# Two interleaved layers and a mixture of experts: steps of single slots instead of frames

**Profile.** How to read it: one execution, slowest core, us unless ns; L and a number is a source line. 1 busy time by engine, 2 the same in 40 slices (tenths; PEclk the granted TensorE clock), 3 DMA queues, 4 the chain that set the end, 5 groups by cost and what they waited for, 6 DMA issues and landing times.

```text
span 1931.2 us, 30744 instructions
## 1 busy us (share of the span) xinstructions
PE 1444.5 (75%) x9750; PEld 1068.8 (55%) x9750; DVE 1203.1 (62%) x3809; ACT 883.7 (46%) x2662; POOL 898.3 (47%) x1320
## 2 busy tenths in 40 slices
PE   5888876999576777778888947765888885767665
PEld 3555555888444545556777825543776763444343
DVE  2233331111249888857556349998778787999994
ACT  3555563544355564545545415633444443344431
POOL 3455555222446655564434246645444444444543
PEclk8778787999878878889999978886998986787777
DMA  5000006777100000234443610003543410000000
GB/s 198 9 9 14 11 9 205 244 242 260 57 9 17 17 1 19 95 107 153 137 166 127 223 35 3 9 11 123 173 160 126 164 36 28 11 5 10 9 3 5
DMA packets 56931, 156.60 MB, mean 81 GB/s; under 512 B 14946, under 2 KB 36052, under 8 KB 43604
## 3 DMA queue, kind: packets, MB, share of 16 engines
q1 hardware_dynamic: 53700, 147.30, 23.0%
q0 software_dynamic: 3072, 7.34, 1.2%
HBM read 140.20 MB, written 14.42 MB: 80 GB/s over the span
## 4 chain that ended last, share of the span: by engine, by line
PE 36%; DVE 27%; issue 11%; POOL 11%; ACT 9%; POOLq 2%; DVEq 2%; DMA 1%; ACTq 0%
DVE rest L1022 12%; PE mb L650 9%; PE mb L657 9%; DVE tops L1030 7%; PE sc L501 5%; POOL etile L853 4%; PE mb L559 3%; PE tb L510 3%; PE mb L524 2%; POOL rden L860 2%; PE mb L631 2%; DVE tops L1003 2%; ACT etile L694 2%; ACT etile L697 1%; POOL tile_rows L909 1%
## 5 line engine op out<-in xcount | busy, mean ns | idle before, releaser
L870 POOL TENSOR_TENSOR etile<-etile,rest 128x375 f32<-128x375 f32 x224 | 215.3, 983 | 387.3 <-DVE rest L1022 387.1
L853 POOL TENSOR_TENSOR etile<-etile,rden 128x375 f32<-128x375 f32 x448 | 354.8, 813 | 38.6 <-issue 7.9
L1022 DVE MATCH_REPLACE8 rest<-tops,rest 128x375 f32<-128x375 f32 x672 | 354.8, 533 | 0.5 <-issue 0.5
L510 PE MATMUL tb<-ident,etile 128*125 128x128 f32 x1344 | 270.9, 331 | 104.4 <-POOL etile L853 102.7
L510 PEld LDWEIGHTS tb<-ident,etile 128*125 128x125 f32 x1344 | 216.1, 223 | 219.1 <-issue 206.2
L1030 DVE MAX8 tops<-rest 128x8 f32<-128x375 f32 x672 | 333.1, 537 | 0.0
L717 ACT ACTIVATE pT<-tb 125x384 f32<-125x384 f32 x448 | 214.8, 501 | 233.9 <-PE tb L510 232.0
L1000 DVE TENSOR_REDUCE top<-sc 128x2 f32<-128x750 f32 x112 | 104.4, 932 | 311.1 <-PE sc L501 310.9
L697 ACT ACTIVATE etile<-sc,negm 128x375 f32<-128x375 f32 x224 | 130.0, 581 | 199.2 <-POOL negm L848 199.0
L501 PE MATMUL sc<-kT,qt 64*128 64x375 f32 (+1 forms) x384 | 126.3, 609 | 101.1 <-ACT etile L694 56.9
L650 PEld LDWEIGHTS mb<-xT,w 128*128 128x128 f32 x1600 | 193.1, 198 | 12.4 <-ACT xnT L756 3.4
(11 more groups left out here) (167 smaller groups left out, 2260.1 us busy)
## 6 DMA issues: line engine op xcount, KB each, us to landing
w<-in_w SPq DMA_DIRECT2D x100, 1024.0 KB, 5.1
ctxT<-in_ctxT SPq DMA_DIRECT2D x32, 375.0 KB, 3.0
b<-in_b SPq DMA_DIRECT2D x50, 128.0 KB, 4.4
xrow<-tile_rows SPq DMA_DIRECT2D x50, 128.0 KB, 4.2
tile_out<-yrow SPq DMA_DIRECT2D x50, 128.0 KB, 5.1
tile_rows<-w SPq DMA_DIRECT2D x3, 768.0 KB, 13.2
out_x<-out_row SPq DMA_DIRECT2D x16, 112.0 KB, 1.9
X<-in_x SPq DMA_DIRECT2D x1, 1680.0 KB, 10.4
```

The source lines that it names most:

```text
L510: mm = pe.transpose(tb[k][0:KCH, t * P:(t + 1) * P], etile[layer][g % RING][:, t * KCH:(t + 1) * KCH], ident[:])
L853: pool.tensor_tensor(e[:], e[:], rden[layer][:, s:s + 1].broadcast_to([P, KEYS]), ALU.mult)\
L870: pool.tensor_tensor(e[:], e[:], rest[(g + i) % RESTS][:], ALU.subtract)
L1022: ins = dve.match_replace(z[:], top[:, 8 * r:8 * r + 8], z[:] if r else e[:], 0.0)
```

**Timings so far.**

| what | value |
| --- | --- |
| median of 3 runs | 1931.24 us (1931.17 to 1932.63) |
| the profiled execution's own time | 1933.07 us |
| its span in the profile | 1931.2 us |
| TensorE matmuls busy | 1444.5 us (75%) |
| TensorE weight loads busy | 1068.8 us (55%) |
| VectorE busy | 1203.1 us (62%) |
| ScalarE busy | 883.7 us (46%) |
| GpSimd busy | 898.3 us (47%) |
| granted TensorE clock, mean | 0.84 |

**Computes.**

```python
x = x + tanh(g_xattn[0]) * attend(layernorm(x), ctx)                    # softmax over 375 keys
x = x + tanh(g_ffn[0])   * experts(layernorm(x))                        # top 2 of 8, hidden 1024, relu
x = x + tanh(g_xattn[1]) * attend_top32(layernorm(x), ctx)              # softmax over the 32 largest of 375
x = x + tanh(g_ffn[1])   * small_experts(layernorm(x))                  # top 4 of 16, hidden 64, relu
# attend_top32
scores = einsum('bhsd,bhnd->bhsn', Q, K) / sqrt(16)
topk_scores, topk_indices = top_k(scores, 32)
weights = softmax(topk_scores)
context = einsum('bhsk,bhskd->bhsd', weights, take(V, topk_indices))
```

**Change tried.** Frames are replaced by steps of one slot. A step holds at most one slot of layer 1, one of layer 0, one unit of expert work and one event; the two layers no longer have to be at the same slot. A unit is D of tile t, U0 and U1 of tile t+1, and R of tile t+2. The list is laid out by a rule: two slots of layer 1 at a time if the groups that they need are added; beside them a slot of layer 0 and a unit as long as the estimated TensorE work so far is less than the estimated VectorE work plus 30 (in tenths of a microsecond). Where layer 1 has to wait for a group, layer 0 and units go on without it. Layer 0 is held back at slot 8 of the second sequence behind a group whose turn hasn't come. The scatters of BASE and the gathers of GET are cut into three events each, every third one of the list in each, and the load of the first rows is an event of its own, ROWS. The preparation for the first sequence of each layer has only the slots that it needs, and the folding of biases (BO, BOX) becomes stages of slot 13. The instructions of each stage stay as they were; every engine's loop over frames and slots becomes a loop over steps.

```diff
-NO_BANK = ("LN1Q", "LN2Q", "LN1F", "LN2F", "GATE2", "PICK", "XB", "BASE0", "GET", "ADD")
-STEPS = ("D", "U0", "U1", "R")
-AFTER = {"R": 0, "U0": 1, "U1": 1, "D": 2}
...
+PREP_SLOTS = ((4, 5, 7, 11, 12, 13), (9, 10, 11, 12, 13))
+NO_BANK = ("LN1Q", "LN2Q", "LN1F", "LN2F", "GATE2", "PICK", "XB", "BASE0", "PUT", "ROWS", "GET", "ADD")
+PUTS = 3
+
+TENSOR = {"Q1": 7, "Q0": 7, "K0": 14, "K1": 14, "V01": 20, "V2": 10, "PV0": 14, "PV1": 14, "O": 10, "XN": 4, "XQ": 4,
+          "GATE": 5, "RANK": 11, "KEYS0": 19, "KEYS1": 19, "SEL": 4, "HWT0": 6, "HWT1": 6, "VAL": 37}
+VECTOR = {"O": 4, "LN1Q": 9, "LN2Q": 4, "LN1F": 9, "LN2F": 4, "PICK": 15, "VAL": 5, "GATE": 10, "GATE2": 8, "RANK": 3}
+UNIT = 76
+BIAS, EXTRA = 30, 9999
...
+class Step:
+
+
+    def __init__(self, one=None, zero=None, experts=(), events=()):
+        self.at = (zero, one)
+        self.experts, self.events = tuple(experts), tuple(events)
+
+    def slot(self, layer):
...
+    def tensor(self, layer):
+        work = [TENSOR.get(stage, 0) for early in (True, False) for who, stage, _ in self.todo(early) if who == layer]
+        return sum(work) + (9 if self.tiles(layer) or self.finish(layer) else 0)
+
+    def vector(self, layer):
+        work = [VECTOR.get(stage, 0) for who, stage, _ in self.todo(False) if who == layer]
+        if self.tiles(layer):
+            work.append((49 if self.even(layer) else 33) if layer else 9 if self.even(layer) else 0)
+        return sum(work)
+
+
+def expert_units(g):
+
+    tiles = range(START[g], START[g + 1])
+    for i in range(len(tiles) + 2):
+        unit = []
+        if i >= 2:
+            unit.append(("D", tiles[i - 2]))
+        if 1 <= i <= len(tiles):
+            unit += [("U0", tiles[i - 1]), ("U1", tiles[i - 1])]
+        if i < len(tiles):
+            unit.append(("R", tiles[i]))
+        yield unit
+
+
+def slots_of(layer):
+    for slot in PREP_SLOTS[layer]:
+        yield -1, slot
+    for n in range(BATCH):
+        for slot in range(SLOTS):
+            yield n, slot
+    for n in range(BATCH, BATCH + (1, 2)[layer]):
+        for slot in range(SLOTS if n == BATCH else 3):
+            yield n, slot
+
+
+class Background:
+
+
+    def __init__(self):
+        self.slots = list(slots_of(0))
+        self.done = -1
+        self.units = []
+        self.g = 0
+        self.waiting = []
+        self.stage = "attend"
+
+    def gated(self):
+
+        return not self.slots or self.slots[0] > (FIRST[self.g + 1], SLOTS - 1)
+
+    def events(self):
+
+        if self.stage == "attend" and self.g < len(SIZES) and self.gated():
+            self.waiting = [("BASE0", self.g), ("BASE", self.g)] + [("PUT", (self.g, i)) for i in range(PUTS)] \
+                + [("ROWS", self.g)]
+            self.stage = "dispatch"
+        if self.stage == "experts" and not self.units:
+            self.waiting = [("GET", (self.g, i)) for i in range(PUTS)] + [("ADD", self.g)]
+            self.stage = "return"
+        if not self.waiting:
+            return []
+        event = self.waiting.pop(0)
+        if not self.waiting:
+            if self.stage == "dispatch":
+                self.units, self.stage = list(expert_units(self.g)), "experts"
+            else:
+                self.done, self.g, self.stage = self.g, self.g + 1, "attend"
+        return [event]
+
+    def unit(self):
+        return self.units.pop(0) if self.units else []
+
+    def free(self):
+
+        g = self.g + (self.stage in ("experts", "return"))
+        return bool(self.slots) and (g >= len(SIZES) or self.slots[0] < (FIRST[g + 1] + 1, 8))
+
+    def slot(self):
+        return self.slots.pop(0) if self.free() else None
+
+    def left(self):
+        return bool(self.slots or self.units or self.waiting or self.g < len(SIZES))
+
+
+def due_now(back, n, slot):
+
+    if n + 1 >= BATCH or slot < 8 and n >= 0:
+        return True
+    return max(g for g in range(len(SIZES)) if FIRST[g] <= n + 1) <= back.done
 
 
 def program():
-    yield Frame(zero=-1)
-    for n in range(7):
-        yield Frame(zero=n)
-    yield Frame(zero=7, starts=tiles_at(0, 0, (4, 6, 7, 8, 9, 10)), events={0: [("BASE0", 0)], 1: [("BASE", 0)]})
-    yield Frame(zero=8, starts=tiles_at(0, 6, (0, 1, 2, 4, 5, 6, 7, 8, 9, 10, 11)))
-    yield Frame(zero=9, starts=tiles_at(0, 17, (0,)), events={3: [("GET", 0)], 4: [("ADD", 0)]})
-    yield Frame(one=-1)
-    yield Frame(zero=10, one=0)
-    yield Frame(zero=11, one=1)
-    yield Frame(zero=12, one=2)
-    yield Frame(zero=13, one=3, starts=tiles_at(1, 0, (4, 6, 8, 10)), events={0: [("BASE0", 1)], 1: [("BASE", 1)]})
-    yield Frame(zero=14, one=4, starts=tiles_at(1, 4, (0, 2, 3, 4, 6, 8, 10)))
-    yield Frame(one=5, starts=tiles_at(1, 11, (0, 1, 2, 3, 4, 5, 6)), events={8: [("GET", 1), ("ADD", 1)]})
-    yield Frame(zero=15, one=6)
-    yield Frame(zero=16, one=7)
-    yield Frame(one=8, starts=tiles_at(2, 0, (4, 7, 9, 11)), events={0: [("BASE0", 2)], 1: [("BASE", 2)]})
-    yield Frame(one=9, starts=tiles_at(2, 4, (0, 3, 6, 9)))
-    yield Frame(one=10, starts=tiles_at(2, 8, (0, 3, 6, 9)))
-    yield Frame(one=11, starts=tiles_at(2, 12, (0, 3)), events={7: [("GET", 2)], 8: [("ADD", 2)]})
-    for n in range(12, BATCH + 2):
-        yield Frame(one=n)
+
+    back, one = Background(), list(slots_of(1))
+    tensor = vector = 0
+    while one or back.left():
+        count = 2 if not one or one[0][0] >= 0 else 1
+        due = bool(one) and due_now(back, *one[min(count, len(one)) - 1])
+        mine = [one.pop(0) for _ in range(min(count, len(one)))] if due else [None] * count
+        if not due:
+            tensor = vector = 0
+        beside = None
+        for i, first in enumerate(mine):
+            work = Step(first)
+            if due:
+                tensor, vector = tensor + work.tensor(1), vector + work.vector(1)
+            if i == 0:
+                beside = not due or count == 1 or tensor < vector + BIAS
+            zero = back.slot() if beside else None
+            work = Step(None, zero)
+            if due and zero:
+                tensor, vector = tensor + work.tensor(0), vector + work.vector(0)
+            unit = []
+            if not due or tensor < vector + BIAS:
+                unit = back.unit()
+                tensor += UNIT if due and unit else 0
+            yield Step(first, zero, unit, back.events())
+        while due and tensor + EXTRA < vector and back.free() and not back.units:
+            for _ in range(2):
+                zero = back.slot()
+                work = Step(None, zero)
+                if zero:
+                    tensor, vector = tensor + work.tensor(0), vector + work.vector(0)
+                yield Step(None, zero, (), back.events())
 
 
...
+                    if stage == "ROWS":
+                        sp.wait_ge(x_scattered, due(x_scattered, 16 * SIZES[arg] * TOP))
+                        for t in (START[arg], START[arg] + 1):
+                            load_rows(t)
...
-                    for i in range(SIZES[arg] * TOP):
-                        at = FIRST[arg] * TOP + i
+                if stage == "PUT":
+                    g, part = arg
+                    for i in range(SIZES[g] * TOP)[part::PUTS]:
+                        at = FIRST[g] * TOP + i
                         pool.indirect_dma_start(io["tile_rows"],
                                                 bass.IndirectOffsetOnAxis(ap=row_of[:, at:at + 1], axis=0),
                                                 kept[:, i // TOP, :], None).then_inc(x_scattered, 16)
                 if stage == "GET":
-                    for k in both:
-                        pool.wait_ge(y_stored[k], 16 * ((START[arg + 1] + 1 - k) // 2))
-                    for i in range(SIZES[arg] * TOP):
-                        at = FIRST[arg] * TOP + i
+                    g, part = arg
+                    if part == 0:
+                        for k in both:
+                            pool.wait_ge(y_stored[k], 16 * ((START[g + 1] + 1 - k) // 2))
+                    for i in range(SIZES[g] * TOP)[part::PUTS]:
+                        at = FIRST[g] * TOP + i
                         pool.indirect_dma_start(mix[i], None, io["tile_out"],
                                                 bass.IndirectOffsetOnAxis(ap=row_of[:, at:at + 1], axis=0))\
                             .then_inc(mix_landed, 16)
 
-            for number, frame in enumerate(program()):
```

More of the change, by code:

```diff
@@ L65 @@
 RESTS = 4
+FIRST_ONLY = ("BO", "BOX")
 PREP = ("K0", "LN1Q", "LN2Q", "XQ", "Q0")
@@ L71 @@
 PLAN = (
[2 rows of a table removed]
[2 rows of a table added]
     {0: ("Q1", "HWT0"), 1: ("HWT1", "K1"), 2: ("XB", "VAL"), 6: ("O", "V01"), 7: ("LN1F", "V2"), 8: ("LN2F",),
[1 row of a table removed]
-)
-NO_BANK = ("LN1Q", "LN2Q", "LN1F", "LN2F", "GATE2", "PICK", "XB", "BASE0", "GET", "ADD")
-STEPS = ("D", "U0", "U1", "R")
-AFTER = {"R": 0, "U0": 1, "U1": 1, "D": 2}
[L82 to L91, removed]
[2 rows of a table added]
+)
@@ L93, in tiles, with even, odd @@
```

(292 more changed lines are left out.)

**Estimate beforehand.** VectorE and TensorE were taken to bound in turns, with VectorE's idle time after 500 us setting the total. Terms of 40, 20 and 40 us, sum 100, took 1931 to 1831 us, 8 times in 10 between 1765 and 1885.

**After the run.** The edit hardly moved the run time (+0.29%).

| | before | after |
| --- | --- | --- |
| median, 12 runs each | 1931.2 us (1930.34 to 1932.63) | 1936.23 us (1934.23 to 1940.05) |
| ratio | | 1.0029, 95% interval 1.002 to 1.0038 |
| span of the profiled execution | 1931.2 us | 1932.9 us |

The kernel became slower by 0.3%. VectorE's busy time stayed (1203.1 and 1203.6 us); TensorE's matmuls were busy 1444.5 us before and 1470.1 after, with the same number of instructions. This is the head of the page of after (columns: busy us, share of the span, instructions; then tenths of busy time in 40 slices).

What follows compares the result with a forecast made beforehand.

Steps and rivals of the forecast that it cites:

- What bounds: From layer 1's top-k on: TensorE bounds beside expert tiles (249 of 300 us busy), VectorE where none run (242 of 250).
- First term: 500 to 575 us: layer 1 starts beside layer 0 once group 0 is added; 40 of 47 idle us back.
- Second term: Group 1's 18 tiles: start at layer 0's tile 13, layer 0 moves ahead, gather wait stays almost whole; 20 us back.
- Third term: Group 2's 14 tiles: start about a frame earlier, spread over five or six frames; 40 of 72 idle us back.
- The way to the other side: Stretches with tiles: in-order queues let units delay score matmuls, 60 us lost, 40 won, 1951 us; slower by over 0.2%: 0.10.

**Why the prediction was wrong.**

Predicted were 1831 us (1765 to 1885); measured were 1936.23, with before at 1931.2. The main cause: the idle time of VectorE was counted as slack that a better layout could take back. But most of it is waiting for TensorE. Of the 271 us of idle time that the prediction added up, the trace of before puts 204 down to TensorE and 45 to the gathers. The work of TensorE stayed the same and was only moved: what the new layout won in one stretch it paid in another. Layer 1 was 56 us ahead at the start of its sequence 4, and 77 us were given back in its sequences 4 to 7. Of these, 33 us lie between sequence 5 and the add of group 1, where the list has ten steps without layer 1 and VectorE is busy 7.4 us of 77. The prediction took 100 of these 271 us as won; from 500 us on VectorE idled 341 us before and 340 after.

Below, a place such as 14.3 is slot 3 of sequence 14.

- What bounds: the prediction had the two engines alternate. In after TensorE was busy 131 of 143 us beside tiles while VectorE had 72, and VectorE was busy 242 of 250 us from 1600 us on, when layer 1 was alone. This step held, but it didn't say how much idle time can be won.
- First term, the early start of layer 1, 40 us back: 20 us came (its first maximum at 535.7 us instead of 555.9), and at the add of group 1 layer 1 was 4 us ahead. 6 us of the 20 were no gain: the add of group 0 came 6 us earlier because it stands earlier in the list, at 8.13 of layer 0 instead of 9.4, and layer 0's sequence 9 began at 521 us instead of 489. And the prediction missed that layer 0's slots take longer beside layer 1: sequence 9 took 60 us there, and 38 us in a kernel that held layer 1 back until it was done. So layer 0 reached its sequence 13 at 827 us instead of 798, the scatters of group 1 began at 838 instead of 813, and the first tile's transposes at 867 instead of 835. With layer 1's start put back, and the list behind it laid out anew by the same rule, layer 1 began 36 us later and the add of group 1 came 3.5 us earlier; that kernel took 1946.1 us, so with the early start the kernel was 10 us faster, a quarter of what was counted.
- Second term, group 1, 20 us back: it failed, this stretch lost. Layer 1 needs the group at slot 8 of sequence 5 in both. By its sequence 5 both kernels had begun eleven tiles, all of them beside sequence 4 in after and four beside sequence 3 in before. Sequence 3 became 27 us shorter and sequence 4 19 us longer. The prediction had layer 0 moving ahead meanwhile, but when layer 1 began sequence 5 layer 0 was at 14.3 and not at 15.0, and the last seven tiles stood partly in steps without layer 1. The stretch up to the add grew from 100.4 to 133.2 us. The wait for the gathers, which was to stay almost whole, shrank from 18.8 to 11.0 us, and more idle time stood ahead of it.
- Third term, group 2, 40 us back: 18 us came in sequences 8 to 11, as four of its tiles were begun in sequence 7 already; 8 of them are the shorter wait for the gathers of group 2, 2.3 us instead of 10.0. 25 us were lost from the add of group 1 to sequence 8, where layer 0's slots and these tiles had moved. From that add to sequence 12 the time was 502.4 us before and 509.2 after, although layer 0 had 25 slots left in after and 28 before. The list also wasn't what the prediction took it for: it said five or six frames, but the tiles begin from 7.10 to 9.8, nine units of them in a row. With the units spread to five frames (7.10 to 11.4) the same stretch took 509.2 us again, so this spacing of the tiles brings nothing by itself.
- The way to the other side that the prediction named, units that hold back the score matmuls, is seen in the trace: VectorE's waits for scores in after reach 16.8 us. Its sum of 60 us lost and 40 won gives 1951 us; measured were 77 lost and 56 and 19 won. Whether bunched units cost more was tried on group 2 alone, where they don't: with its units spread, the kernel took 1935.3 us.

The Trainium skill, in PSUM — Partial Sum Buffer (Engine vs sequencer instructions), says that matmuls start and complete in program order and that the queues of VectorE, ScalarE and GpSimd are strictly first in, first out. For TensorE this case's trace agrees: the score matmuls at 1110.81 us came right behind the last matmuls of a tile's second product, begun at 1109.64 us, and VectorE took the maximum of these scores at 1111.78 us.

What stays open: a kernel that lets the last seven tiles of group 1 begin beside layer 1 up to slot 6 of its sequence 5, as before, with all else as after, was not run, so the 33 us of that stretch are located by the trace and not isolated by an experiment. Nor is it settled what sets the stretch from the add of group 1 to sequence 12. In the new layout it goes with the slots of layer 0 that are left at the add: 509.2, 509.2 and 508.5 us with 25 slots (in after, with the tiles of group 2 spread, and with extra slots of layer 0 put in), 520.5 with 27 (layer 1's start put back) and 536.7 with 31 (one part for the scatters), but no kernel changed this number alone, and before took 502.4 us with 28. VectorE's waits for scores in that stretch go the same way, 66.5 us in after, 71.8 with the start put back, 80.0 with one part, and 53.8 before. That the old layout put the parts of a tile into three successive slots and the new one puts parts of three tiles into one step is a possible cause, not tested.

**What to carry to other kernels.**

Where two engines take turns as the bound, don't add up the idle time of the one as what a new order of work can win; for each piece that is moved, follow what it delays, and look for the lead at the next point at which everything has to be done (here the add of a group). Two streams side by side slow each other (here a sequence of layer 0 took 60 us beside layer 1 and 38 alone; a sequence of layer 1 took 69 to 83 us beside layer 0 and 63 alone), and if the slowed stream is what releases the next batch of work, the early start is paid back. Compare how far each stream has got, and not only the one that bounds: a lead of 23 us at the add with layer 0 six slots further back ended as a loss of 6 us.

**What the runs showed of the hardware.**

Extra slots of layer 0 didn't raise TensorE's busy time. From 536 to 858 us TensorE was busy 242 us at a granted clock of 0.83 with one slot of layer 0 beside each of layer 1, and 246 us when extra slots of layer 0 were put in, though VectorE was then busy 235 us instead of 287. The extra slots had steps of their own, without layer 1, so this is the price of that order of work; it doesn't show that TensorE could take no more.

The scatters cost GpSimd about the same in parts as in a row. In after, the second part of the scatters of group 1, four of twelve, reads (GpSimd in order of time):

```profile
850.40 1.03 POOL L1004 DMA_INDIRECT tile_rows<-kept,row_of  x1 [0.17 <-issue]
851.74 0.94 POOL L1004 DMA_INDIRECT tile_rows<-kept,row_of  x1 [0.30 <-issue]
852.99 0.94 POOL L1004 DMA_INDIRECT tile_rows<-kept,row_of  x1 [0.31 <-issue]
854.24 0.94 POOL L1004 DMA_INDIRECT tile_rows<-kept,row_of  x1 [0.30 <-issue]
```

There are 1.25 us from one to the next. Twelve in a row held GpSimd 15 us before; cut in three, the same twelve lasted from 837.5 to 862.2 us with other work between. The loads of the first rows wait for the last of them, so the tiles begin later: the first transposes came 29.1 us after the first scatter began, before 22.1.
